# A mixture of experts that sends each token row to its two experts through DRAM, in place of all eight experts on every row

**Trace summary.** How to read it: one execution, slowest core, us unless ns; L and a number is a source line. 1 busy time by engine, 2 the same in 40 slices (tenths; PEclk the granted TensorE clock), 3 DMA queues, 4 the chain that set the end, 5 groups by cost and what they waited for, 6 DMA issues and landing times. The chain is left out here.

```text
span 2167.3 us, 40155 instructions
## 1 busy us (share of the span) xinstructions
PE 1898.2 (88%) x13162; PEld 1235.1 (57%) x13228; DVE 1657.1 (76%) x4446; ACT 1377.9 (64%) x4617; POOL 745.4 (34%) x683
## 2 busy tenths in 40 slices
PE   4999999999999649999987769999969366999998
PEld 2555555555555326777754447777745143666665
DVE  3889898899888759999965569999946666665666
ACT  3888888888888637888862258888832525322322
POOL 3556555655565433323322233233222312000000
PEclk9999999999999859999998979999989677999999
DMA  6000000000000000000001000000011000000000
GB/s 195 2 1 2 2 2 2 2 2 2 2 2 2 1 5 11 16 16 15 12 20 30 12 9 11 16 16 16 16 24 25 1 1 1 6 6 6 10 6 11
DMA packets 40800, 28.81 MB, mean 13 GB/s; under 512 B 23954, under 2 KB 33810, under 8 KB 40594
## 3 DMA queue, kind: packets, MB, share of 16 engines
q1 hardware_dynamic: 40594, 26.24, 4.7%
HBM read 10.51 MB, written 2.10 MB: 6 GB/s over the span
## 5 line engine op out<-in xcount | busy, mean ns | idle before, releaser
L406 ACT ACTIVATE a_E<-a_psS,a_nm 128x128 f32<-128x128 f32 (+1 forms) x1028 | 419.4, 428 | 30.8 <-DVE a_nm L240 28.3
L211 POOL TENSOR_SCALAR a_aT<-a_dT 128x384 f32<-128x384 f32 x256 | 309.4, 1209 | 299.3 <-PE a_psO L524 185.9
L240 DVE TENSOR_REDUCE a_nm<-a_psS 128x2 f32<-128x256 f32 (+1 forms) x514 | 259.9, 546 | 44.1 <-PE a_psS L491 43.4
L487 PE MATMUL a_psS<-a_kT,a_qm 32*128 32x128 f32 (+1 forms) x2064 | 240.6, 351 | 5.5 <-issue 3.7
L265 DVE SCALAR_TENSOR_TENSOR a_d<-a_E,a_cf 128x128 f32<-128x128 f32 (+1 forms) x512 | 219.1, 468 | 28.0 <-DVE a_cf L254 1.8
L406 ACT ACTIVATION_READ_ACCUMULATOR a_E<-a_psS,a_nm 128x1 f32 x1028 | 219.0, 213 | 0.0
L1585 ACT ACTIVATE mx_sl<-mx_psG 128x512 f32<-128x512 f32 x128 | 76.5, 598 | 216.5 <-PE mx_psG L1763 215.8
L825 POOL TENSOR_TENSOR b0rn<-b0ss,minus_half 128x16 f32<-128x16 f32 x36 | 107.1, 2976 | 224.0 <-DVE b0ss L861 224.0
L825 POOL TENSOR_TENSOR b1rn<-b1ss,minus_half 128x16 f32<-128x16 f32 x36 | 107.1, 2976 | 223.3 <-DVE b1ss L861 223.3
L415 ACT ACTIVATE a_dT<-a_psT 128x384 f32<-128x384 f32 x256 | 126.8, 495 | 74.3 <-PE a_psT L500 71.5
L487 PEld LDWEIGHTS a_psS<-a_kT,a_qm 32*128 32x128 f32 x2064 | 136.6, 186 | 55.6 <-issue 35.8
(11 more groups left out here) (304 smaller groups left out, 4515.7 us busy)
## 6 DMA issues: line engine op xcount, KB each, us to landing
b0v<-b0v SPq DMA_DIRECT2D x34, 128.0 KB, 2.3
b1v<-b1v SPq DMA_DIRECT2D x34, 128.0 KB, 2.3
out_dram<-mx_res SPq DMA_DIRECT2D x8, 256.0 KB, 2.3
f0z<-F SPq DMA_DIRECT2D x9, 128.0 KB
f1z<-F SPq DMA_DIRECT2D x9, 128.0 KB
f0z<-F SPq DMA_DIRECT2D x9, 127.0 KB
f1z<-F SPq DMA_DIRECT2D x9, 127.0 KB
wqk<-in_wqkv_dram SPq DMA_DIRECT2D x2, 512.0 KB, 4.5
```

The lines of the kernel that those rows point to most:

```text
L211: pool.tensor_scalar(aT[:, s, :], dT[:, s, :], 0.0, None, ALU.max).then_inc(positived.sem, 1)
L240: ins = dve.tensor_reduce(nm[:, s, t, :], psS[:, s, :, (0, P)[t]:(P, 384)[t]], axis=AX.X, op=ALU.max, negate=True)
L406: ins = act.activation(E[:, s, m, c0:c1], psS[:, s, m, c0:c1], ACT.Exp, bias=nm[:, s, t, m:m + 1], accum_out=Z[:, p, h, t, m:m + 1])
L487: pe.matmul(psS[:, s, m, c0:c1], qm[rows, p, a, r, t * P:(t + 1) * P], kT[rows, p, a, 0:c1 - c0], start=(t == 0), stop=False)
```

**Starting point.**

| | before |
|---|---|
| time, median of 3 | 2167.28 us |
| the profiled execution's own time | 2169.09 us |
| its span, first to last instruction | 2167.3 us |
| TensorE busy | 1898.2 us (88%) |
| VectorE busy | 1657.1 us (76%) |
| ScalarE busy | 1377.9 us (64%) |
| GpSimd busy | 745.4 us (34%) |
| granted TensorE clock, mean | 0.947 |
| add and norms "n2" begin | 1772.4 us |

**Computes.**

```python
logits = xt @ router_w.T                      # 4096 x 8
topk_vals, topk_idx = jax.lax.top_k(logits, 2)
g = jax.nn.sigmoid(topk_vals)
g = g / (g.sum(axis=-1, keepdims=True) + 1e-10)
out = jnp.zeros_like(xt)
for e in range(8):
    ge = jnp.sum(jnp.where(topk_idx == e, g, jnp.zeros_like(g)), axis=-1)
    h = jax.nn.silu(xt @ w_gate[e]) * (xt @ w_up[e])      # 4096 x 256
    out = out + ge[:, None] * (h @ w_down[e])
```

**Modification.** The stage "n2" becomes `dispatch`: beside the add and the norms it routes each row, counts per expert how many rows came before it (products with a triangle and with ones), and GpSimd scatters each row, with its token number and its first expert's number, to two places of a DRAM array with a region for each expert. `mixture_of_experts` works out from the counts where tiles of 128 rows lie, at most 72 with one expert each; it loads a tile, reads the expert's number into a register, applies that expert alone, with the weights at a register's address, and GpSimd scatters the results by token to a second DRAM array. A last stage fetches both results of each token, weights, adds, normalises and stores them. The DRAM array of rows is filled with blanks during the first attention. Semaphores of more stages are given back.

```diff
+def hand_on(nc):
+    nc.clear_and_free_semaphores(LENT)
+    LENT.clear()
...
+NE = 8
+NT = 4
+GROUPS = TILES // NT
+ROW = D + 2
+PAD = 1e6
+SLOTS = 2 * TILES + NE
+SHARE = 8
...
+def dispatch(nc, X, F, rows, consts, c, w, ctx, filled, fills):
...
+            def send(g):
+                pool.wait_ge(placed, g + 1)
+                pool.wait_ge(paid, g + 1)
+                pool.sem_inc(held, 1)
+                for t in range(NT):
+                    for choice in range(2):
+                        pool.indirect_dma_start(
+                            rows, bass.IndirectOffsetOnAxis(ap=posu[:, g, choice, t:t + 1], axis=0),
+                            pay[:, g * NT + t, :], None).then_inc(sent, 16)
+            for g in range(GROUPS + 5):
+                if g < GROUPS:
+                    inner.power(pool, g)
+                if 2 <= g < GROUPS + 2:
+                    outer.power(pool, g - 2)
+                if g == 4:
+                    pool.wait_ge(filled, 16 * fills)
+                if g >= 5:
+                    send(g - 5)
+            pool.wait_ge(sent, 16 * 2 * TILES)
+            def choose(g):
+                dve.wait_ge(r_full, g + 1)
+                ins = dve.tensor_copy(lo[:, of(g), :], psR[:, g % 2, 0:NT * NE].rearrange("p (t e) -> p t e", t=NT))
+                ins.then_inc(r_used, 1)
+                dve.wait_ge(r_used, g + 1)
+                apart(dve, APART["dve"])
+                for t in range(g * NT, (g + 1) * NT):
+                    ins = dve.max(top[:, t, :], lo[:, t, :])
+                own_steps.mark(ins)
+                own_steps.last()
+                apart(dve, APART["dve"])
+                for t in range(g * NT, (g + 1) * NT):
+                    ins = dve.max_index(idx[:, t, :], top[:, t, :], lo[:, t, :])
+                own_steps.mark(ins)
+                own_steps.last()
+                own_steps.mark(dve.tensor_copy(idf[:, of(g), :], idx[:, of(g), 0:2]))
+                own_steps.last()
+                own_steps.mark(dve.tensor_tensor(
+                    hot[:, g, :, :, :], eid[:, :].unsqueeze(1).unsqueeze(1).broadcast_to([P, 2, NT, NE]),
+                    idf[:, of(g), :].rearrange("p t c -> p c t").unsqueeze(3).broadcast_to([P, 2, NT, NE]),
+                    ALU.is_equal))
+                dve.tensor_copy(pay[:, of(g), D + 1:ROW], idf[:, of(g), 0:1]).then_inc(first_named, 1)
+                own_steps.last()
+                dve.tensor_tensor(both[:, g, :, :], hot[:, g, 0, :, :], hot[:, g, 1, :, :], ALU.add)\
+                   .then_inc(hot_ready, 1)
+                dve.wait_ge(hot_ready, g + 1)
+                own_steps.mark(dve.tensor_reduce(inc[:, g, :], both[:, g, :, :].rearrange("p t e -> p e t"),
+                                                 axis=AX.X, op=ALU.add))
+                own_steps.last()
+                dve.tensor_tensor(seen[:, g + 1, :], seen[:, g, :], inc[:, g, :], ALU.add).then_inc(seen_ready, 1)
+            def place(g):
+                dve.wait_ge(k_full, g + 1)
+                dve.tensor_tensor(rank[:, g, :, :], psK[:, g % 2, 0:NT * NE].rearrange("p (t e) -> p t e", t=NT),
+                                  c["region"][:, :].unsqueeze(1).broadcast_to([P, NT, NE]), ALU.add)\
+                   .then_inc(k_used, 1)
+                dve.wait_ge(k_used, g + 1)
+                own_steps.mark(dve.tensor_tensor(
+                    mine[:, g, :, :, :], hot[:, g, :, :, :],
+                    rank[:, g, :, :].unsqueeze(1).broadcast_to([P, 2, NT, NE]), ALU.mult))
+                own_steps.last()
+                own_steps.mark(dve.tensor_reduce(pos[:, g, :, :], mine[:, g, :, :, :], axis=AX.X, op=ALU.add))
+                own_steps.last()
+                dve.tensor_copy(posu[:, g, :, :], pos[:, g, :, :]).then_inc(placed, 1)
...
+            def ranks(g):
+                pe.wait_ge(hot_ready, g + 1)
+                pe.wait_ge(seen_ready, g + 1)
+                if g >= 2:
+                    pe.wait_ge(k_used, g - 1)
+                flat = both[:, g, :, :].rearrange("p t e -> p (t e)")
+                pe.matmul(psK[:, g % 2, 0:NT * NE], c["tri"][:, :], flat, start=True, stop=False)
+                for back in range(1, NT):
+                    pe.matmul(psK[:, g % 2, back * NE:NT * NE], c["ones"][:, :], flat[:, 0:(NT - back) * NE],
+                              start=False, stop=False)
+                pe.matmul(psK[:, g % 2, 0:NT * NE].rearrange("p (t e) -> p t e", t=NT), c["ones"][:, :],
+                          seen[:, g, :].unsqueeze(1).broadcast_to([P, NT, NE]), start=False, stop=True)\
+                  .then_inc(k_full, 1)
...
+def mixture_of_experts(nc, X, F, out, rows, results, consts, c, w, pay, top, seen):
...
+            @block.sync
+            def _(sp):
+                sp.wait_ge(listed, 1)
+                for i in range(SLOTS):
+                    if i % SHARE == 0:
+                        _, at = nc.values_load_multi_w_load_instructions(
+                            c["place"][0:1, i:i + SHARE], engines=(mybir.EngineType.SP,), min_val=0,
+                            max_val=(NE + 1) * TILES * P - P)
+                    if i >= RING:
+                        sp.wait_ge(x_full, (i - RING) // 2 + 1)
+                        sp.wait_ge(aimed, (i - RING) // SHARE + 1)
+                    sp.dma_start(xin[:, i % RING, :], rows[bass.ds(at[i % SHARE], P), :])\
+                      .then_inc(landed[i % RING], 16)
+            @block.gpsimd
+            def _(pool):
+                for i in range(SLOTS):
+                    pool.wait_ge(y_ready, i + 1)
+                    if i % SHARE == 0:
+                        pool.wait_ge(aimed, i // SHARE + 1)
+                    pool.indirect_dma_start(results, bass.IndirectOffsetOnAxis(ap=targetu[:, i:i + 1], axis=0),
+                                            y[:, i % 4, :], None).then_inc(scattered[i % 4], 16)
+                for k in range(4):
+                    pool.wait_ge(scattered[k], 16 * (SLOTS // 4))
+                def aim(n):
+                    mark, last = own_steps.mark, own_steps.last
+                    share = slice(n * SHARE, (n + 1) * SHARE)
+                    ring = slice(n * SHARE % RING, n * SHARE % RING + SHARE)
+                    for i in range(n * SHARE, (n + 1) * SHARE):
+                        x_of(dve, i)
+                    mark(dve.tensor_tensor(other[:, share], xin[:, ring, D + 1], expert[:, share], ALU.not_equal))
+                    last()
+                    mark(dve.scalar_tensor_tensor(out=target[:, share], in0=other[:, share], scalar=float(TILES * P),
+                                                  in1=xin[:, ring, D], op0=ALU.mult, op1=ALU.add))
+                    last()
+                    dve.tensor_tensor(targetu[:, share], target[:, share], c["trash"][:, share], ALU.min)\
+                       .then_inc(aimed, 1)
+                def gate_up(i):
+                    dve.wait_ge(silued, i + 1)
+                    if i >= 2:
+                        dve.wait_ge(t_full, i - 1)
+                    dve.tensor_tensor(h[:, i % 2, :], psG[:, i % 2, UP:UP + HID], sl[:, i % 2, :], ALU.mult)\
+                       .then_inc(h_ready, 1)
+                def move_y(i):
+                    dve.wait_ge(y_full, i + 1)
+                    if i >= 4:
+                        dve.wait_ge(scattered[i % 4], 16 * (i // 4))
+                    dve.tensor_copy(y[:, i % 4, :], psY[:, i % 2, 0:D]).then_inc(y_ready, 1)
...
+                tiles_of_experts()
+                gates()
+                gate_up(0)
+                for i in range(SLOTS + 1):
+                    if i % SHARE == 0 and i < SLOTS:
+                        aim(i // SHARE)
+                    if i + 1 < SLOTS:
+                        gate_up(i + 1)
+                    if i >= 1:
+                        move_y(i - 1)
+                def silu(i):
+                    act.wait_ge(g_full, i + 1)
+                    if i >= 2:
+                        act.wait_ge(h_ready, i - 1)
+                    act.activation(sl[:, i % 2, :], psG[:, i % 2, 0:HID], ACT.Silu).then_inc(silued, 1)
+                def move_h(i):
+                    act.wait_ge(t_full, i + 1)
+                    if i >= 2:
+                        act.wait_ge(y_full, i - 1)
+                    act.activation(hT[:, i % 2, :], psH[:, i % 2, 0:HID], ACT.Copy).then_inc(hT_ready, 1)
...
+                def turn_x(q):
+                    for i in (2 * q, 2 * q + 1):
+                        x_of(pe, i)
+                    if q >= 1:
+                        pe.wait_ge(xT_ready, q)
+                    for a in range(2):
+                        ins = pe.transpose(psX[:, a * P:(a + 1) * P], xin[:, (2 * q + a) % RING, 0:D], ident[:, :])
+                    ins.then_inc(x_full, 1)
+                def gate_up(i):
+                    pe.wait_ge(xT_ready, i // 2 + 1)
+                    if i >= 2:
+                        pe.wait_ge(h_ready, i - 1)
```

(235 more changed lines are left out.)

361 lines of the change are left out of this document (152 added, 209 removed).

**Effect.** Run time went down by 2.5%.

The changed kernel takes 2115.32 us (median of 4 runs, 2113.74 to 2117.38); the kernel before took 2169.6 us in the same comparison. The ratio is 0.975 with a 95% interval of 0.9733 to 0.9768: faster by 2.5%. The profiled execution's span is 2115.6 us against 2167.3 before.

A forecast was written before the change was run, and what follows sets the result against it. The prediction took TensorE to bound the last 395 us with its expert products; new terms 115 + 12 + 158 + 6 + 47 + 5 = 343 us gain 52, giving 2115 us, 8 in 10 between 2045 and 2225.

The forecast's parts named there:

- TensorE bounds the stage before: Expert stage of the kernel before: TensorE sets the end, busy 332 of 340 us from 1800 to 2140 us.
- 2.2 us a tile, 158 us: Expert tiles: 72 tiles with two in flight, taken at 2.2 us each, 158 us in all.
- seven steps with two in flight: Each tile passes TensorE, ScalarE, VectorE, TensorE, ScalarE, TensorE, VectorE, two tiles at once; basis for 2.2 us a tile.
- 118 to 142 us: TensorE's work for all 72 tiles: one 512-column product, two down products and three turns each, up to 2.0 us a tile.
- Scatters at 1.3 us, 83 us: Dispatch: 64 row scatters by GpSimd, estimated at 1.3 us of issue each, 83 us, all on the path.
- 2.5 us a scatter: Strongest rival: GpSimd builds scatter addresses slowly; dispatch 190 us, tiles 180, end near 2215 us; slower by over 0.3% given 0.28.
- 12 us between the last scatter and the first tile: Between dispatch and tiles: the tile list and first loads take 12 us.
- 6 us of drain: Right after the last tiles: a drain of 6 us before the closing stage.
- 47 us for the closing stage: Last stage fetches both results, weights, normalises and adds: eight groups at about 4.5 us plus ends, 47 us.
- 5 us of set-up: Start of the kernel: a few microseconds of added set-up, taken as 5 us.
- 32 us until the first scatter: Start of dispatch: about 32 us until the first group is placed, ahead of the scatters.
- The sum of terms, 343 us: Add and norms to the end: 115 + 12 + 158 + 6 + 47 + 5 = 343 us in place of 395, gaining 52.

**Why the prediction was right, and where its terms were not.**

**The main cause.** The kernel is faster because the expert stage has 72 pairs of a tile and an expert in place of 256: it took about 346 us before and its 72 tiles take 156.5 us now, 190 us less. Of that, 135 us are given back by new stages: 101 us more ahead of the first tile, where the issue of 64 row scatters by GpSimd takes 87 us, and 34 us more behind the last. That TensorE's time counts in full in the tiles is shown by issuing each tile's 512-column product twice: two tiles took 4.99 in place of 3.27 us, 2 x 0.86 more. The kernel took some 46 us longer and not 62, as TensorE's stops for register reads shrank from 2.25 to about 1.46 us and its clock stayed up behind them.

**TensorE bounds the stage before: right, but VectorE stood close behind it.** With TensorE's products in the kernel before cut to about what the changed kernel does, and every other engine left at full width, the time fell by 103 us and not by the about 185 us that these products take at the full clock. VectorE was then busy 204 of the stage's 245 us; in most of the rest it stood for TensorE, whose products in the two experts left whole ran in part at the lower clock (0.90 in the mean). Routing had to take away VectorE's work for the six unchosen experts too, and it did: VectorE is busy 50 of 156 us in the tiles. The prediction counted all of TensorE's saving, which holds only because the others' work shrinks with it.

**2.2 us a tile, 158 us: the size was right by luck, the reason was wrong.** It was argued from the tile's way through seven steps with two in flight. The trace shows TensorE without a gap at 1.64 us a tile, the lower end of the 118 to 142 us that the prediction gave for TensorE's work, as a turn costs 0.11 us where it allowed up to 0.22. The rest is a cost the prediction did not have: once in eight tiles TensorE's queue reads the next expert numbers into registers and the array stands about 2.3 us. Behind seven of the eight stops its granted clock fell; around one of them it was 0.77 over 6.8 us, the stop included, against 0.99 ahead of it. With the weights at a fixed place and no such reads the tiles took 124.8 in place of 156.5 us and the kernel 2084.23 us: 31 us. Two errors nearly cancelled: 0.56 us a tile too much for the pace, 40 us, against 31 us of stops and about 7 us of start and end left out.

**Scatters at 1.3 us, 83 us: right, on a guess.** No row of the kernel before priced a scatter, and nothing in the prediction works out the 1.3. They come every 1.265 us, 64 in 87.2 us with the powers between them. The 2.5 us a scatter by which the kernel would have been slower did not come: each call costs GpSimd 0.96 us and 0.30 of issue. But it isn't a sum of calls alone: with half of the scatters left out the kernel took 2094.63 us, 21 less and not 40, because VectorE, ScalarE and TensorE hand a group round in 10 to 11.4 us and the scatters then wait for it. The Trainium skill ("DMA: Bandwidth & Descriptors", section "Anatomy of one DMA — SWDGE (gpsimd) path") fits a DMA on the GpSimd path with 2.0 us and bytes over 436,000 per us; for the 66,560 bytes of one scatter that gives an estimate of 2.15 us. The trace shows 2.3 us from issue to landing in the median, close to it. The same section calls the making of descriptors small and variable; scatters of half as many rows took only 0.06 us less, which agrees for the part that grows with rows, while a call still held GpSimd for 0.9 us here.

**12 us between the last scatter and the first tile: too small.** It was 18.5 us: 7 us for landing and the change of stage, 6 us of a product and VectorE's small steps for the list, 5.5 us until the first load has landed. **6 us of drain and 47 us for the closing stage: together too large by 9.** The last scatter began at 2070.4 us and the first fetch at 2079.0; the closing stage ran at 3.1 us a group in place of 4.5 and took 36.6 us from that fetch. **5 us of set-up: not shown.** The norms began at 1775.6 us against 1772.4; in single traces of the two variants of the changed kernel that differ only behind that point they began at 1773.6 and 1772.0 us, so 3 us is no difference that a single trace can show.

**32 us until the first scatter: right**, 33.5 us from the first norm. The sum of terms, 343 us, met 3.2 + 340 measured, and that close a hit is luck: dispatch up to the last scatter was 6 us longer than forecast and the list of tiles 6.5 us longer, the tiles 1.5 us, the stretch behind them 9 us and the set-up 2 us shorter, and these cancelled.

**What to carry to other kernels.**

When sparse work replaces dense work, the stage falls only to what the busiest engine then needs, so look whether the work of the next busiest engine shrinks too, and not TensorE's alone; then price every stage that moving the rows adds, since here 135 of 190 us went back to it. A scatter of 64 or 128 rows cost GpSimd nearly the same, about 0.9 us a call: move more rows in fewer calls if an instruction allows it (not tried here), and before cutting calls look at what paces their inputs. Reads of registers in TensorE's queue should stand where products are still queued behind which they hide: eight stops of 2.3 us cost 18.1 us, and the lower clock behind them another 13.6.

**What the runs showed of the hardware that was not expected.**

- A scatter by GpSimd of 128 rows of 520 bytes took 0.97 us on the engine in the mean, one of 64 rows 0.91 us, and the next could start 0.30 us later.
- TensorE stood for 2.25 us in a stretch at a granted clock of 0.99; over the 6.8 us that begin with this stop the clock was 0.77 in the mean, with single products at 1.2 GHz (records of 1.92 in place of 1.02 us). So it went behind seven of eight stops of 2.15 to 2.39 us. With a second product of 0.86 us queued in each tile, its eight stops were 1.29 to 1.51 us and the clock of the whole stretch 0.98.
- Addressing the weights by a register cost TensorE nothing that shows: 3.27 us for two tiles with it and without.
- With half of the scatters left out, VectorE, ScalarE and TensorE handed the first five groups round at 10 to 11.4 us each, while VectorE was busy 30 of 65 us. Which of the hand-overs would shorten it was not tried.
